# Constant loads on two counts, a table load of ScalarE and identity products of TensorE ahead of a stage, and a new order around the expert tables

## The edit

The position table and the identity get a count of their own and are issued first; the other constants follow, with the weights for queries, keys and values first, and the late constants are issued right behind them, ahead of the stores of zero rows. GpSimd forms x of tile 0, and TensorE transposes it, on the first count alone; the waits for the other constants and the masks stand behind that. ScalarE drops its waits for the constants and the zero stores and runs one exponential on a constant at the beginning. Between the parts TensorE runs 20 products of the identity with itself, into a bank whose content nobody reads, once the ninth table step is done. VectorE copies the weights of the first slot before the landing-count table, and does the parts of that slot that need its rows behind that table.

```diff
--- before.py
+++ after.py
@@ -39,6 +39,7 @@
 W = D + 1 + E
 U = 4
 ROWS = ("bv", "bo", "b2", "gamma1", "beta1", "gamma2", "beta2")
+KEEP = 20
 SKEW = 8
 RING = 16
 
@@ -160,6 +161,7 @@
 
 
 
+        warm_sb = sb("warm_sb", [P, 1])
         imp = sb("imp", [P, E])
         rinv = sb("rinv", [P, E])
         until = [sb(f"until{n}", [P, 2 * E]) for n in range(4)]
@@ -223,6 +225,7 @@
 
 
         tok_in = sem("tok_in")
+        first_in = sem("first_in")
         consts_in = sem("consts_in")
         late_in = sem("late_in")
         moe_in = sem("moe_in")
@@ -400,16 +403,21 @@
 
 
 
-        CONSTS = [(id_sb[:], ident), (mask_sb[:], hmask), (betas_sb[:], betas), (bqk_sb[:], bqk), (pe_sb[:], pe),
-                  (counts_sb[:], counts), (hid[:, 0, :], tri), (wqkv_sb[:], w_qkv), (rows_sb[:], rows)]
+        FIRST = [(pe_sb[:], pe), (id_sb[:], ident)]
+        CONSTS = [(wqkv_sb[:], w_qkv), (bqk_sb[:], bqk), (mask_sb[:], hmask), (betas_sb[:], betas),
+                  (counts_sb[:], counts), (hid[:, 0, :], tri), (rows_sb[:], rows)]
         LATE = [(wo_sb[:], wo), (w1_sb[:], w1), (b1_sb[:], b1), (w2_sb[:], w2), (wa_sb[:], wa),
                 (wqk_sb[:], wqk), (rw_sb[:], rw), (tile_no_sb[:], tile_no)]
 
         @block.sync
         def _(sp):
             sp.dma_start(tok_sb[:], tok).then_inc(tok_in, 16)
+            for dst, src in FIRST:
+                sp.dma_start(dst, src).then_inc(first_in, 16)
             for dst, src in CONSTS:
                 sp.dma_start(dst, src).then_inc(consts_in, 16)
+            for dst, src in LATE:
+                sp.dma_start(dst, src).then_inc(late_in, 16)
 
             sp.wait_ge(zeros_ready, 3)
             sp.dma_start(regions[E * R:E * R + SPARE * P, :].rearrange("(s p) w -> p s w", p=P),
@@ -417,8 +425,6 @@
             for n in range(U):
                 sp.dma_start(out[TOKENS + 2 * n * P:TOKENS + 2 * (n + 1) * P, :].rearrange("(s p) d -> p s d", p=P),
                              zero_rows[:, 2 * n:2 * n + 2, 0:D]).then_inc(spare_out, 16)
-            for dst, src in LATE:
-                sp.dma_start(dst, src).then_inc(late_in, 16)
             sp.wait_ge(x_ready, 1)
             sp.dma_start(m1_sb[:], m1).then_inc(moe_in, 16)
             sp.dma_start(m2_sb[:], m2).then_inc(moe_in, 16)
@@ -544,6 +550,8 @@
             pool.memset(vpad[:], 0.0).then_inc(setup, 1)
             pool.memset(pads[:], 0.0).then_inc(setup, 1)
             pool.memset(zero_rows[:], 0.0).then_inc(setup, 1)
+            pool.wait_ge(first_in, 16 * len(FIRST))
+            embed(0)
             pool.wait_ge(setup, 8)
             pool.wait_ge(consts_in, 16 * len(CONSTS))
             pool.wait_ge(mask_step, 3)
@@ -555,7 +563,8 @@
             def body(i):
                 if i > 0:
                     at(i, 0, gather)
-                at(i, 0, embed)
+                if i > 0:
+                    at(i, 0, embed)
                 at(i, 8, sc1)
                 at(i, 0, res)
                 at(i, 3, h1b)
@@ -599,10 +608,7 @@
 
         @block.tensor
         def _(pe_):
-            pe_.wait_ge(consts_in, 16 * len(CONSTS))
-            pe_.wait_ge(setup, 8)
-
-            pe_.wait_ge(mask_step, 11)
+            pe_.wait_ge(first_in, 16 * len(FIRST))
             def transposed_pair(dst, src):
                 pe_.transpose(dst[:, 0:P], src[:, 0:P], id_sb[:])
                 return pe_.transpose(dst[:, P:2 * P], src[:, DT:D], id_sb[:])
@@ -803,10 +809,16 @@
                 pe_.matmul(RANK, tri_bf[:], chosen_sum[:], start=True, stop=True)
                 pe_.matmul(COUNT, ones_bf[:], chosen_sum[:], start=True, stop=True).then_inc(rank_ps, 1)
 
+            xT(0)
+            pe_.wait_ge(consts_in, 16 * len(CONSTS))
+            pe_.wait_ge(setup, 8)
+            pe_.wait_ge(mask_step, 11)
+
             def body(i):
                 if i == 1:
                     pe_.wait_ge(late_in, 16 * len(LATE))
-                at(i, 0, xT)
+                if i > 0:
+                    at(i, 0, xT)
                 at(i, 6, lg)
                 at(i, 4, qk2_rest)
                 at(i, 5, a)
@@ -838,6 +850,9 @@
 
             pe_.wait_ge(imp_ready, T)
             pe_.matmul(IMP, ones_sb[:], imp[:], start=True, stop=True).then_inc(imp_ps, 1)
+            pe_.wait_ge(table_step, 9)
+            for n in range(KEEP):
+                pe_.matmul(ps[:, 7, 0:P], id_sb[:], id_sb[:], start=True, stop=True)
             pe_.wait_ge(moe_in, 32)
             pe_.wait_ge(imp_read, 1)
             pe_.wait_ge(table_ready, 2)
@@ -902,9 +917,8 @@
 
         @block.scalar
         def _(act):
-            act.wait_ge(consts_in, 16 * len(CONSTS))
-            act.wait_ge(zeros_ready, 3)
-            act.wait_ge(spare_out, 16 * (1 + U))
+            act.wait_ge(setup, 1)
+            act.activation(warm_sb[:], half_sb[:], ACT.Exp)
 
             def copy(dst, src):
                 return act.activation(dst, src, ACT.Copy)
@@ -1426,14 +1440,11 @@
             dve.reciprocal(rinv[:], rinv[:]).then_inc(rinv_ready, 1)
             dve.wait_ge(rinv_ready, 1)
 
-            def fetch_weights(g, n):
-
+            def expert_of(g, n):
+                return dve.value_load(expert_tab[0:1, bass.ds(U * g + n, 1)], min_val=0, max_val=E - 1)
+
+            def copy_weights(g, n, e):
                 j = U * g + n
-                e = dve.value_load(expert_tab[0:1, bass.ds(j, 1)], min_val=0, max_val=E - 1)
-                dve.wait_ge(xr_in[n], 16 * (g + 1))
-                if later(g):
-                    dve.wait_ge(yo_ready, j - U + 1)
-                dve.tensor_tensor(prod[:, n, :], xr[:, n, D + 1:W], rinv[:], ALU.mult).then_inc(prod_ready, 1)
                 if later(j - 1):
                     dve.wait_ge(up_ps, j - 1)
                 dve.tensor_copy(w1_now[:, n % 2, :], m1_sb[:, bass.ds(e, 1), :].rearrange("p a k -> p (a k)")
@@ -1442,6 +1453,16 @@
                     dve.wait_ge(down_ps, j - U + 1)
                 dve.tensor_copy(w2_now[n], m2_sb[:, bass.ds(e, 1), :].rearrange("p a k -> p (a k)")
                                 ).then_inc(w2_ready, 1)
+
+            def weigh(g, n):
+                j = U * g + n
+                dve.wait_ge(xr_in[n], 16 * (g + 1))
+                if later(g):
+                    dve.wait_ge(yo_ready, j - U + 1)
+                dve.tensor_tensor(prod[:, n, :], xr[:, n, D + 1:W], rinv[:], ALU.mult).then_inc(prod_ready, 1)
+
+            def shares(g, n, e):
+                j = U * g + n
                 dve.wait_ge(prod_ready, j + 1)
                 dve.tensor_reduce(both[:, n:n + 1], prod[:, n, :], AX.X, ALU.add).then_inc(both_ready, 1)
                 if later(g):
@@ -1453,6 +1474,12 @@
                 dve.tensor_tensor(share[:, n:n + 1], prod[:, n, bass.ds(e, 1)], both[:, n:n + 1],
                                   ALU.mult).then_inc(share_ready, 1)
 
+            def fetch_weights(g, n):
+                e = expert_of(g, n)
+                weigh(g, n)
+                copy_weights(g, n, e)
+                shares(g, n, e)
+
             def evacuate_results(g, n):
                 j = U * g + n
                 dve.wait_ge(down_ps, j + 1)
@@ -1473,7 +1500,8 @@
                 shifted_by(fetch_weights, g, n, -1)
 
             dve.wait_ge(moe_in, 32)
-            fetch_weights(0, 0)
+            first = expert_of(0, 0)
+            copy_weights(0, 0, first)
             dve.tensor_tensor(before, before, until[3][0:1, None, E:].broadcast_to([1, SLOTS, E]),
                               ALU.mult).then_inc(earlier_step, 1)
             dve.wait_ge(earlier_step, 1)
@@ -1491,6 +1519,8 @@
             dve.wait_ge(earlier_step, 6)
             even = earlier_tab[:, :, 0:1].rearrange("p s n -> p (s n)")
             dve.tensor_scalar(even, earlier_f, 16.0, None, ALU.mult).then_inc(earlier_ready, 1)
+            weigh(0, 0)
+            shares(0, 0, first)
             slot_tiles(dve, expert_step)
             evacuate_results(SLOTS // U - 1, U - 2)
             evacuate_results(SLOTS // U - 1, U - 1)
```

## What the kernel has to compute

```python
# x: (64, 128) token numbers; then everything is per sequence of 128 rows, D = 192, H = 12 heads of 16
def tok(tokens):                       # transformer layer
    x = emb[tokens] + pos_encoding     # the position table and the gathered rows
    q, k, v = heads(x @ wq + bq), heads(x @ wk + bk), heads(x @ wv + bv)
    w = softmax(q @ k.T / sqrt(16))
    h1 = layer_norm(x + (w @ v) @ wo + bo, gamma1, beta1)
    return layer_norm(h1 + relu(h1 @ w1 + b1) @ w2 + b2, gamma2, beta2)

def attn(x):                           # energy attention, 12 heads
    Q, K = x @ Wq.T, x @ Wk.T          # per head
    a = softmax(Q @ K.T * betas)
    return T1(Wq, K, a) + T2(Wk, Q, a)

def ffn(x):                            # 8 experts, 2 of them for each row
    probs = softmax(x @ router_w.T)
    p, i = top_k(probs, 2)
    running = 1 + 0.1 * (probs.sum(0) - 1) + 0.01     # sums over all 8192 rows
    s = p / running[i]; s = s / s.sum(-1)
    return sum over the 2 experts of s * (silu(x @ w1[i].T) @ w2[i].T)

h = tok(x); h = h + attn(layernorm(h)); h = h + ffn(layernorm(h))
```

## Where the time went without the edit

| what | value |
|---|---|
| time, median of 3 runs | 1788.43 us (1786.49 to 1789.87) |
| the profiled execution, its own time | 1790.02 us |
| its span in the trace | 1788.2 us |
| mean granted clock of TensorE | 0.985 |
| TensorE busy | 1660.1 us (93%) |
| VectorE, ScalarE, GpSimd busy | 76%, 63%, 60% |
| first product on an activation (query, key, value) | starts at 23.65 us |
| ninth table step done | 1287.72 us |
| first slot's rows used by VectorE | 1295.68 us |
| first expert result written by VectorE | 1307.99 us |

### Its profile

The page is one execution under the profiler, slowest core; times in us unless marked ns, Lnnn a source line. Parts: engine busy times, 40 slices in busy tenths (PEclk is TensorE's granted clock), DMA queues, the critical chain, the costliest instruction groups (busy, mean ns, idle before and its releaser), DMA issues.

```text
span 1788.2 us, 52444 instructions
## 1 busy us (share of the span) xinstructions
PE 1660.1 (93%) x17554; PEld 1443.4 (81%) x17554; DVE 1354.7 (76%) x4649; ACT 1123.4 (63%) x4626; POOL 1069.8 (60%) x1313
## 2 busy tenths in 40 slices
PE   3899999999999999999999999998489999999997
PEld 2788888888888888888888888887378888888886
DVE  2788888888888888888888888887555555555554
ACT  2788888888888878888888788786222222222221
POOL 2456666666667666666666666665335555555555
PEclk8999999999999999999999999999689999999999
DMA  7000000000000000000010000000123333333333
GB/s 261 8 13 24 22 22 25 22 24 25 20 25 24 20 24 23 22 25 24 20 27 22 20 27 22 20 25 22 49 49 58 56 57 59 56 59 57 58 57 43
DMA packets 63811, 67.84 MB, mean 38 GB/s; under 512 B 9857, under 2 KB 59522, under 8 KB 63362
## 3 DMA queue, kind: packets, MB, share of 16 engines
q0 software_dynamic: 28800, 32.85, 11.2%
q1 hardware_dynamic: 34242, 32.05, 5.9%
q10 hardware_dynamic: 576, 0.41, 0.1%
HBM read 30.02 MB, written 35.27 MB: 37 GB/s over the span
## 4 chain that ended last, share of the span: by engine, by line
POOL 32%; DMA 23%; issue 21%; DVE 10%; PE 8%; POOLq 4%; ACT 1%; SPq 1%; DVEq 0%; ACTq 0%
DMA out<-prob,dest 13%; DMA regions<-xs,slot 8%; POOL h_ring L492 5%; POOL xs L524 4%; POOL regions L534 3%; POOLq L581 3%; POOL xg L467 3%; POOL sd L488 2%; POOL out L592 2%; POOL sd L495 2%; POOL ptick_sb L590 2%; POOL kb_lo L507 2%; POOL h_ring L479 2%; POOL x L474 2%; POOL rt L503 2%
## 5 line engine op out<-in xcount | busy, mean ns | idle before, releaser
L919 ACT ACTIVATE prob<-ps,nmax 128x128 f32<-128x128 f32 x1536 | 541.4, 385 | 37.9 <-DVE nmax L1114 37.3
L919 ACT ACTIVATION_READ_ACCUMULATOR prob<-ps,nmax 128x1 f32 x1536 | 346.0, 225 | 0.0
L1048 ACT ACTIVATE prob<-ps 128x512 f32<-128x512 f32 x136 | 81.2, 597 | 358.2 <-PE ps L867 358.2
L656 PE MATMUL ps<-id_sb,prob 128*128 128x128 f32 x1536 | 239.7, 281 | 28.5 <-DVE y L1142 12.9
L592 POOL DMA_INDIRECT out<-prob,dest x136 | 217.5, 1600 | 48.9 <-issue 47.0
L1114 DVE TENSOR_REDUCE nmax<-ps 128x4 f32<-128x512 f32 (+1 forms) x256 | 235.9, 947 | 11.5 <-PE ps L643 11.5
L656 PEld LDWEIGHTS ps<-id_sb,prob 128*128 128x128 f32 x1536 | 175.7, 143 | 69.1 <-issue 27.0
L863 PE MATMUL ps<-prob,w_now 128*128 128x128 f32 x1088 | 152.7, 284 | 23.6 <-DVE w_now L1439 21.4
L1125 DVE TENSOR_TENSOR prob<-prob,rsum 128x1024 f32<-128x1024 f32 x128 | 170.5, 1332 | 2.2
L863 PEld LDWEIGHTS ps<-prob,w_now 128*128 128x128 f32 x1088 | 136.5, 193 | 43.5 <-DVE w_now L1439 38.5
L590 POOL TENSOR_TENSOR ptick_sb<-half_sb 128x1 f32<-128x1 f32 x136 | 46.5, 342 | 184.7 <-DMA out<-prob,dest 112.5
(11 more groups left out here) (234 smaller groups left out, 4933.1 us busy)
## 6 DMA issues: line engine op xcount, KB each, us to landing
probT<-regions SPq DMA_DIRECT2D x136, 100.5 KB, 1.9
m_sb<-in_m SPq DMA_DIRECT2D x2, 3072.0 KB, 15.7
out<-h_ring SPq DMA_DIRECT2D x64, 96.0 KB, 1.6
out<-prob,dest POOLq DMA_INDIRECT x136
regions<-xs,slot POOLq DMA_INDIRECT x128, 2.6
w_sb<-in_w SPq DMA_DIRECT2D x2, 576.0 KB
xg<-in_emb,idx_sb POOLq DMA_INDIRECT x64, 3.4
regions<-zero_rows SPq DMA_DIRECT2D x1, 804.0 KB, 4.8
```

The lines of the kernel that those rows point to most:

```text
L656: mm = pe_.transpose(dst[:, n * P:(n + 1) * P], src[:, 4 * part + n, :], id_sb[:])
L919: e = act.activation(dst[:, h, :], bank[:, n * P:(n + 1) * P], ACT.Exp, bias=nm[:, h:h + 1], accum_out=ls[:, h:h + 1])
```

## A guess before measuring

ScalarE was taken to bound the beginning, and half clock and late weights to slow the first up products between the parts: 1788.4 - 9 - 4 = 1775.4 us. Predicted 1775 us, range 1770 to 1781.

## On the chip

Faster: a run takes 0.7% less time than it did.

| | before | after |
|---|---|---|
| time, median of 6 runs | 1789.15 us (1786.32 to 1795.42) | 1777.05 us (1775.75 to 1778.26) |
| ratio, 95% interval | | 0.993 (0.9912 to 0.9948) |
| span of the profiled execution | 1788.2 us | 1776.5 us |
| mean granted clock | 0.985 | 0.990 |

What follows compares the result with a forecast made beforehand.

Steps and rivals of the forecast that it cites:

- both savings reach the end: Both places lie ahead of a stage that keeps TensorE busy to its end, so their savings should reach the end.
- The size at the beginning: Start of kernel: tile 0's projections about 11 us earlier, less 2 us for GpSimd's gather sharing the DMA; gain 9 us.
- The 11: Beginning: without ScalarE's wait, constants and masks (last step 12.04 us) limit; tile 0's projections start near 12.4 us, about 11 us earlier.
- The reason given for the 2 us: Beginning: GpSimd's gather shares the DMA with late constants and expert weights, which come earlier; 2 us taken off.
- the predicted limit: Beginning: GpSimd scales tile 0's last heads only behind forming x of tile 1; scaling would move from 32.44 to 21.3 us.
- The rival: Beginning: tile 1's gather queues until near 40 us, scaling comes 8 us later, time 1792 us; slower given 0.03.
- The size between the parts: Between the parts: second up product 2.5 us sooner, about 2 us more from a risen clock, possible 1 us overrun; gain 4 us.
- The overrun: Between the parts: the identity products, some 9 us ahead of the first rows, could overrun by 1 us.

## Review

### Why the prediction was right

**Main cause of the outcome.** The kernel is 12.1 us faster (1789.15 to 1777.05 us, ratio 0.993, 0.9912 to 0.9948). About two thirds come from the beginning (7.75 of the 11.7 us in the profiled pair, by the end of the ninth table step), and there from ScalarE no longer waiting for the stores of zero rows and for its table load. With that part alone in the kernel before, tile 0's projections start at 14.86 us instead of 23.65 us and the time falls by 7.2 us (ratio 0.9945, 0.9917 to 0.9973); with only the wait for the zero rows and their stores put back into the changed kernel they start at 22.91 us and the kernel takes 1799.13 us, 8.4 us more than the change on the same chip (1790.78 us). The rest comes from between the two parts: with it alone the first expert result comes 16.5 us after the ninth table step instead of 20.3, and the ratio is 0.9965 (0.9941 to 0.999).

**That both savings reach the end** was right. From the first expert result to the end all but one of the profiled executions take 480.2 to 481.7 us, whenever that result came (one took 482.3 us).

**The size at the beginning** was predicted as 9 us: 11 us by which tile 0's projections start sooner, less 2 us because GpSimd forms x of tile 1, whose gather shares the DMA with other loads, before it scales tile 0's last heads. The lead at that scaling was 9.2 us (32.44 to 23.26 us). The size was met, but the steps to it were not, so it was partly luck. The 11 was 10.3 us: the constants and masks were taken to be done at 12.04 us as before, but with the new order of the loads VectorE's last setup step starts at 13.02 us (12.6 to 12.7 us in four other runs with that order, 12.04 to 12.07 us in the three with the old one). **The reason given for the 2 us did not bind in the profiled pair.** The gather of tile 1 let GpSimd form x at 21.15 us, against 20.86 us before, and GpSimd then waited 0.98 us for VectorE. What took 1 us instead was TensorE's clock: the score products of tile 0 (queries times keys) spanned 2.1 us (18.61 to 20.68 us) where they had spanned 1.1 us (28.74 to 29.87 us) before. Lines of the kernel before; after the change the same two read 18.61 1.24 and 19.62 1.06:

```profile
28.74 0.71 PE L643 MATMUL ps<-kbd_lo,qT 32*128 32x256 f32 x8 [1.62 <-DVE kbd_lo L1103]
29.27 0.60 PE L643 MATMUL ps<-kbd_hi,qT 32*128 32x256 f32 x4
```

This difference is no effect of the change. With only the part between the two parts changed, the same first eight instructions start at 29.63 us and take 1.24 us; with the whole change but VectorE's old order between the parts, they start at 18.31 us and take 0.71 us:

```profile
18.31 0.71 PE L649 MATMUL ps<-kbd_lo,qT 32*128 32x256 f32 x8 [1.62 <-DVE kbd_lo L1117]
...
22.20 0.58 POOL L480 TENSOR_TENSOR x<-xg,pe_sb 128x192 f32<-128x192 f32 x1 [6.72 <-DMA xg<-in_emb,idx_sb]
...
23.29 1.03 POOL L489 TENSOR_TENSOR prob<-prob,rsum 128x512 f32<-128x512 f32 x1
```

In that execution GpSimd formed x of tile 1 at 22.20 us and scaled tile 0's last heads right behind it, without a wait for VectorE: there the predicted limit did bind, and at the same time (23.29 us). The two limits lie within about 1 us of each other.

In the profiled pair another 1.4 us of the lead went before the ninth table step (7.75 us there); part of it is two dips of the granted clock, at 53 and 70 us, that the profiled execution of before doesn't have: they stretched the pairs of projection instructions of tiles 3 and 4 from 0.39 to 0.64 us. The run with only the part between the parts changed had such a dip too (0.63 us at 64 us), so they are no effect of the change that the runs can show.

**The rival, a gather of tile 1 that queues behind all the loads until 40 us,** did not occur: GpSimd was idle 5.4 us for tile 1's gather after the change and 5.4 us before. In the six other executions it was 5.5 to 6.7 us with the new order of the loads and 6.0 and 6.1 us with the old. The expert weights were issued at 18.06 us, when that gather had been under way since 14.74 us. Tile 2's took longer (7.14 us, against 6.67 before), and tile 2 had slack: its x was formed at 32.55 us, and ScalarE copied it only at 38.49 us.

**The size between the parts** was predicted as 4 us: 2.5 for VectorE's order (the first slot's weights ahead of the landing-count table, its row work behind it), 2 for the clock that the identity products raise, less a possible overrun of the identity products. It was 4.1 us (20.3 to 16.2 us from the ninth table step to the first result). In the pair both terms came out: the second up product starts 2.2 us sooner after the ninth step (14.83 to 12.66 us), and the first result follows its start 1.9 us sooner (5.44 to 3.51 us), at the high clock. The landing-count table began 3.0 us sooner and not 4.

How much the identity products give depends on when the clock would have risen without them. In the profiled run without them it rose before the second up product, and the first result came only 1.2 us later than with them (17.4 us). Without the new order it came 5.3 us later (21.4 us), about where it was in the two executions with neither (20.3 and 21.0 us), although the identity products were there: 2.7 us because the second up product had to wait for its weights, and 2.5 us because the granted clock had fallen back to 0.50 behind the first up product, so that the second took 2.08 us instead of 1.16. The fall came ahead of the wait for the weights (2.77 us) and not by it, and what made the clock fall there is not shown. So the order of VectorE gives 2 to 3 us by itself, and the identity products give 1 to 2 us where the clock stays up; each of these figures rests on single executions. The overrun did not come: the 40 instructions took 7.2 us and ended 1.2 us before the rows arrived; the clock rose while they ran.

The clock before and after bears out what the Trainium skill says in "TensorE: Matmul & The Clock Gate", section "What's actually happening": the throttled state is the default and activity lifts it. Between the parts the rows agree: 0.50 in 1280 to 1284 us while the products begin, 1.00 from 1288 us on. The table load took 1.28 us in the trace, and from that the early load alone would be worth an estimated 1.3 us. About the same figure, 1283 ns, stands in the Trainium skill, "ScalarE: Activation LUTs", section "What ACT_TABLE_LOAD costs". With the load early and the wait for the zero stores kept, the projections of tile 0 came 0.7 us sooner than before; the last zero store released ScalarE 0.5 us later in that execution (22.39 us instead of 21.92).

**What stays open.** The long part in between, from the first projection to the ninth table step, took 1264 to 1280 us in eight profiled executions: 1264.1 us before and 1266.6 us after in the pair, 1270.1 us without identity products, and 1278 to 1280 us in the five others, whatever was changed; the changed kernel itself took 1266.6 us once and 1278.4 us once. This spread is larger than the change, and its cause wasn't sought. So the share of each part is known better from the intervals of the traces than from the times.

### What to carry to other kernels

Follow the first tile through every engine and ask of each wait which buffer or result it guards: here ScalarE waited for stores that nothing in tile 0 reads, and taking that wait away, with the table load, gave 8.8 of the 10.3 us by which the first projections moved. Products that only keep the clock up are worth their place if the clock is still up when the real work runs: here it stayed up in four executions and fell again in a fifth, so read the durations of the work behind them and not only the clock while they run. Where a part gains, check that the interval from there to the end stays the same, which separates a saving from run-to-run drift. And before a slow instruction is put down to a change, look for it in runs that do not have the change.

### What the runs showed of the hardware

- A granted clock of 1.00 at the very beginning of a trace need not be full speed. In the changed kernel the windows from 18 to 32 us all read 1.00, yet the score products at 18.61 us spanned 2.1 us. In the run with VectorE's old order they spanned 1.1 us (18.31 to 19.44 us), and its window of 18 to 20 us reads 1.00 too; the instructions' own durations tell. The Trainium skill, "TensorE: Matmul & The Clock Gate", section "Seeing it yourself", warns that the clock's trace events can be unreliable; here the reading and the durations did disagree.
- With the identity products but VectorE's old order the clock rose and then fell again. TensorE was busy 1.52 of the 4 us from 1300 to 1304 us, which read 0.98; the next 4 us read 0.50.
- The kernel before took 1789.15 us (median) in the runs beside the change and 1801.5 us in two later sets, on two different chips. From the first projection to the ninth table step five of the six profiled executions of those sets took 1278 to 1280 us and the sixth 1270.1 us, against 1264.1 and 1266.6 us in the pair.
